# A fused attention and mixture-of-experts block on one Trainium2 core: the convolution beside attention, a new order of stages, fewer zeroed rows

## The chip, the cores and the metric

One core of one Trainium2 chip (trn2) runs the kernel. The metric is device microseconds from start to end of one launch. The kernel before took 661.65 us, the median of three runs from 658.75 to 671.98.

A core has five engines with a list of instructions each: TensorE (PE in the profile, its weight loads PEld), VectorE (DVE), ScalarE (ACT), GpSimd (POOL) and SyncE (SP), which here only starts DMAs. An engine runs its list strictly in order; the lists meet through semaphores.

## The reference

The input x is 8 batches of 1024 rows of 128 numbers. Each batch goes through an attention block and an expert block, both with a layer normalisation in front, a scale and a shift per batch (from a small "mod" product) and a gate behind:

```python
h = layernorm(x) * (1 + ca) + sa
q, k, v, o_gate = h @ Wq.T, h @ Wk.T, h @ Wv.T, h @ Wg.T      # 8 heads of 16; q and k get rotary embedding
num = q @ (k.T @ v) * scale + v.sum()                          # linear attention, per head
den = q @ k.sum() * scale + 1024
o = num / den + conv5(v, lepe_w) + lepe_b                      # 5 taps along the rows, per channel
x = x + ga * ((o * o_gate) @ Wo.T)
h = layernorm(x) * (1 + cb) + sb
gates = top 2 of softmax((h @ Wr + br) / 5), normalised        # 8 experts
x = x + gb * sum(gate_e * (gelu(h @ W1[e] + b1[e]) @ W2[e] + b2[e]))
```

## The kernel before

All numbers are float32. A batch passes through named stages, and every engine's list is made from one table. `AT` gives each stage a tick, `T` and `T_EXPERTS` (both 121) the shift from one batch to the next; `BY_TICK` sorts all stages of all batches, and `schedule` calls each engine's `stage` function in that order (lines 40 to 69). So the table alone decides what each engine does first. Attention of batch b + 2 or so runs beside the experts of batch b.

The stages, in the order of one batch:

- `load` (SP, line 268) brings x of a batch; `stat1`, `pow1`, `app1` normalise it (VectorE line 650, POOL lines 602 to 607, ScalarE line 484); `xT` transposes it (line 330).
- `qkv` (line 340) multiplies by Wq, Wk, Wv, in eight tiles; VectorE rotates q and k with two products with a table and a sum (lines 763 to 767). The table `rope_f` holds cosine and sine twice side by side, for q and for k.
- `vT`, `kv`, `qT`, `den`, `dn` are the linear attention (lines 347 to 379). `v_t` is v transposed, with two zero columns at either end. `dn` ends with the product of numerator and reciprocal denominator in `heads`, 512 columns at a time (line 785).
- `conv_0` to `conv_4`: five passes over all 1024 columns add the taps to `heads` (line 747). The first waits for both products.
- `gate`: both halves of h @ Wg (line 386). `out`: VectorE adds the bias and multiplies by the gate in one instruction a half (line 794), then TensorE projects (line 395).
- `stat2`, `pow2`, `app2`, `x1T`, `logit` (line 410): residual, second normalisation, transposes, router logits. `choose`, `soft`, `place` (lines 672 to 739) pick two experts a row on VectorE and compute each row's slot in a list sorted by expert, of 23 tiles of 128 rows. `prefix` (lines 419, 421) counts rows on TensorE between them.
- `scat_0` to `scat_7`: POOL writes the normalised rows to their slots in DRAM with 16 indirect DMAs (line 629). The DRAM buffer `x_sort` exists five times (`LAG`), and SP fills all five with zeros at the start, with 30 DMAs (line 310), since slots can stay empty. POOL's first scatter waits for all 30.
- `w`, `xg`: SP loads the weights of each tile's expert (line 277, a ring of 8) and the sorted rows, in groups of four tiles (line 286). `xsT`, `l1`, `l2`, `oev`, `ost`: transposes (line 434), first layer (line 446), gelu on ScalarE (line 563), second layer (line 457), eviction and store to DRAM. `l1` and `l2` go by couples of tiles, 12 a batch.
- `gat_0` to `gat_7`: POOL gathers each row's two expert outputs with 16 indirect DMAs (line 639). The first waits until all outputs of the batch are stored. `comb`, `b2`, `fin`, `store` (lines 814 to 826) weigh, add and store.

Attention has three PSUM banks, which its products take in turn (`USES`, `ORDER`, `owner_before`): a product waits until the one three places before it in TensorE's order has been read. So `kv` waits for the reader of the logits of another batch, VectorE's line 672, when `logit`, `vT` (two banks) and `kv` follow each other.

The order that results around the change, written as stage.batch: on VectorE `dn_1.0 conv_0.0 ... conv_4.0 stat1_0.1 stat1_1.1 out_0.0`; on POOL, in the middle, `scat_4.2 pow2.3 scat_5.2 gat_1.0 scat_6.2 scat_7.2 gat_2.0 ... gat_6.0 scat_0.3 scat_1.3 gat_7.0 scat_2.3 scat_3.3 pow1.5 gat_0.1`, two DMAs each; on TensorE `dn_0.3 xsT_0.1` at the start of the experts of batch 1.

Of the kernel before, what the change touches and what calls it, by code (L numbers as in the profile page):

```python
# [39 lines left out]
T, T_EXPERTS = 121, 121  # L40
AT = {"load": -108, "stat1_0": -11, "stat1_1": -9, "pow1": -4, "app1_0": -4, "app1_1": -4, "xT_0": 0,
# [3 lines left out]
      "app2_1": 130, "x1T_0": 130, "x1T_1": 133, "logit": 152, "choose": 155, "prefix": 176, "soft": 170,  # L45
# [14 lines left out]
EXPERTS = ("w", "xg", "xsT", "l1", "l2", "oev", "ost", "gat", "b2", "comb", "fin", "store")  # L60
BY_TICK = sorted((at + b * (T_EXPERTS if name.partition("_")[0] in EXPERTS else T), b, k, name)
                 for k, (name, at) in enumerate(AT.items()) for b in range(B))

def schedule(stage):
    for _, b, _, name in BY_TICK:
# [7 lines left out]
        "gate": lambda n: ["gate_0", "gate_1"], "kv": lambda n: ["kv"], "den": lambda n: ["den"],  # L73
# [14 lines left out]
def adaln_moe_kernel(nc, x, wqkvg, wo, wmod, c_t, lepe, w_route, b_route, w_all, b2, rope, consts, out):  # L88
    with ExitStack() as ctx:
# [14 lines left out]


# [7 lines left out]
        rope_f = sb("rope_f", [P, 2, J, 2 * D])  # L113
# [33 lines left out]
        rden_x = qk[:, 0:JC, :].rearrange("p j (h d) -> p (j h) d", d=DK)  # L147
        heads = sb("heads", [P, S])
# [23 lines left out]
        x_sort = [dram(f"x_sort{i}", (ROWS, D)) for i in range(LAG)]  # L172
# [740 lines left out]
```

## Time and profile before

| what | value |
|---|---|
| median of the runs (lowest to highest) | 661.65 us (658.75 to 671.98) |
| the profiled execution: its time, its span | 665.08 us, 663.3 us |
| busy: PE, PEld, DVE, ACT, POOL | 460.9, 381.5, 325.6, 294.5, 305.2 us |
| mean granted TensorE clock | 0.816 of full speed |
| indirect DMAs on POOL: scatters, gathers | 128 and 128 |
| DMA over the span | 110.37 MB, 166 GB/s |

The profile comes from one execution on the chip. Its span is the time from the first to the last instruction; the execution's own time is a little longer. Busy is the time in which an engine had an instruction at work. In the timeline a row begins with its start and its length in us, then engine, line, operation and shapes; x4 says how many instructions were merged, and the last bracket is the engine's idle time before them with what ended it. "remote" there means that the semaphore came at that time, though the instruction recorded as its cause had ended long before.

### The profile page before, as it was taken

The numbers are of one execution on the slowest core, as the hardware profiler recorded it, in microseconds if no ns is written. First come the engines' busy times: TensorE is split into PE (matmuls) and PEld (weight loads), VectorE is DVE, ScalarE is ACT, GpSimd is POOL, SyncE is SP. The second block draws the span as 40 slices with busy tenths as digits, with TensorE's granted clock in tenths as the row PEclk, the third lists the DMA queues.
The fourth block names the chain that finished last, engine by engine and source line by source line (L and its number), as shares of the span: only waits on it lengthen the run. The fifth ranks groups of instructions, "written<-read, shape, count | busy, mean of one in ns | idle before, by whom it ended". The sixth has DMA issues, their size and how long they took to land.

```text
span 663.3 us, 9845 instructions
## 1 busy us (share of the span) xinstructions
PE 460.9 (69%) x2808; PEld 381.5 (58%) x2808; DVE 325.6 (49%) x1031; ACT 294.5 (44%) x789; POOL 305.2 (46%) x325
## 2 busy tenths in 40 slices
PE   2757947999997588859983998599719622781811
PEld 1434736788785568658762875587618622671700
DVE  2557888856742477546761774376232300130143
ACT  1425425695683257615761565346603411451300
POOL 1103164560557164745574468535664472036063
PEclk9897869899897698968995899589865765795665
DMA  7971015686685467736872676367818532983422
GB/s 257 315 216 33 9 48 153 180 255 193 182 252 147 112 178 191 228 88 192 233 222 69 196 218 192 82 185 220 246 47 250 170 115 78 297 232 107 128 80 59
DMA packets 116886, 110.37 MB, mean 166 GB/s; under 512 B 10137, under 2 KB 88481, under 8 KB 116577
## 3 DMA queue, kind: packets, MB, share of 16 engines
q1 hardware_dynamic: 83888, 80.31, 43.0%
q0 software_dynamic: 8192, 16.79, 8.4%
q10 hardware_dynamic: 24752, 12.64, 6.3%
q8 instruction: 23, 0.38, 0.2%
q14 instruction: 31, 0.25, 0.1%
HBM read 77.52 MB, written 32.19 MB: 165 GB/s over the span
## 4 chain that ended last, share of the span: by engine, by line
PE 42%; another core or an unknown queue 21%; DVE 10%; issue 7%; ACT 6%; DMA 5%; SPq 4%; POOL 3%; ACTq 0%; POOLq 0%; DVEq 0%
PE ps_o L457 10%; PE ps_hid L446 7%; PE bank L340 4%; PE bank L374 3%; DMA wbuf<-in_w_all 3%; ACT hid L563 3%; PE ps_x L434 2%; PE bank L353 2%; PE bank L395 2%; SPq L276 2%; POOL og L639 2%; PE bank L368 2%; SPq L277 2%; DMA xg<-x_sort 2%
## 5 line engine op out<-in xcount | busy, mean ns | idle before, releaser
L629 POOL DMA_INDIRECT x_sort<-xn,slots x128 | 133.6, 1044 | 151.4 <-DVEq L730 116.0
L639 POOL DMA_INDIRECT og<-o_sort,slots x128 | 128.3, 1002 | 111.9 <-DMA o_sort<-o_s 49.8
L563 ACT ACTIVATE hid<-ps_hid,wbuf 128x128 f32<-128x128 f32 x368 | 105.7, 372 | 133.5 <-remote 80.1
L457 PE MATMUL ps_o<-wbuf,hid 128*128 128x128 f32 x736 | 113.0, 302 | 57.5 <-ACT o_s L571 36.9
L457 PEld LDWEIGHTS ps_o<-wbuf,hid 128*128 128x128 f32 x736 | 101.9, 213 | 62.4 <-ACT hid L563 37.8
L446 PE MATMUL ps_hid<-xs_t,wbuf 128*128 128x128 f32 x736 | 110.9, 297 | 21.0 <-ACT xs_t L553 15.8
L446 PEld LDWEIGHTS ps_hid<-xs_t,wbuf 128*128 128x128 f32 x736 | 101.0, 209 | 35.7 <-ACT xs_t L553 17.0
L814 DVE SCALAR_TENSOR_TENSOR u<-og,gate,ps_z 128x128 f32<-128x128 f32 x64 | 21.5, 337 | 133.0 <-PE ps_z L465 103.3
L340 PE MATMUL bank<-wqkvg_f,h 128*128 128x384 f32 x128 | 51.6, 525 | 6.6 <-ACT v L509 3.0
L553 ACT ACTIVATE xs_t<-ps_x,mod 128x512 f32<-128x512 f32 (+1 forms) x48 | 36.6, 764 | 39.3 <-PE ps_x L434 26.0
L747 DVE SCALAR_TENSOR_TENSOR heads<-v_t,lepe_f,heads 128x1024 f32<-128x1024 f32 x40 | 51.3, 1284 | 1.0
L763 DVE TENSOR_TENSOR qk_cos<-bank,rope_f 128x256 f32<-128x256 f32 x64 | 26.9, 420 | 50.5 <-PE bank L340 29.4
L602 POOL TENSOR_SCALAR shift<-mv 128x8 f32<-128x8 f32 x16 | 4.7, 293 | 78.1 <-DVE mv L655 78.0
L353 PE MATMUL bank<-v,qk 128*128 128x129 f32 x128 | 22.6, 349 | 25.1 <-DVE logit L672 25.1
L484 ACT ACTIVATE xn<-xs,shift,rstd 128x128 f32<-128x128 f32 x64 | 25.5, 488 | 31.4 <-POOL shift L607 31.4
L353 PEld LDWEIGHTS bank<-v,qk 128*128 128x128 f32 x128 | 21.7, 264 | 26.4 <-issue 26.4
L340 PEld LDWEIGHTS bank<-wqkvg_f,h 128*128 128x128 f32 x128 | 22.5, 200 | 22.3 <-ACT v L509 8.3
L434 PE MATMUL ps_x<-consts_f,xg 128*128 128x128 f32 x184 | 31.8, 299 | 3.8 <-DMA xg<-x_sort 3.8
L395 PE MATMUL bank<-wo_g,heads 128*128 128x128 f32 x128 | 20.2, 314 | 17.8 <-DVE heads L794 8.9
L571 ACT ACTIVATE o_s<-ps_o 128x512 f32<-128x512 f32 (+1 forms) x48 | 28.2, 588 | 7.2 <-remote 3.5
L465 PE MATMUL ps_z<-b_f,gates_t 64*128 64x512 f32 x32 | 20.2, 712 | 14.8 <-DVE u L817 14.8
L509 ACT ACTIVATE v<-bank 128x128 f32<-128x128 f32 x64 | 17.0, 283 | 28.9 <-DVE qk_sin L764 23.2
(121 smaller groups left out, 685.7 us busy)
## 6 DMA issues: line engine op xcount, KB each, us to landing
wbuf<-in_w_all SPq DMA_DIRECT2D x184, 257.0 KB
xg<-x_sort SPq DMA_DIRECT2D x40, 256.0 KB
o_sort<-o_s ACTq DMA_DIRECT2D x40, 256.0 KB
x_sort<-zero SPq DMA_DIRECT2D x25, 256.0 KB, 3.8
xs<-in_x SPq DMA_DIRECT2D x8, 512.0 KB
out<-y SPq DMA_DIRECT2D x16, 256.0 KB, 3.4
rope_f<-in_rope SPq DMA_DIRECT2D x1, 2048.0 KB, 10.8
x_sort<-xn,slots POOLq DMA_INDIRECT x128
```

What stands on the lines that cost most here:

```text
L340: pe.matmul(of(f"qkv_{j}", b)[:, 0:3 * D], h1[i][:, t], wqkvg_f[:, 0:3 * D], start=True, stop=True)\
L353: last = pe.matmul(of("kv", b)[:, 0:D + 1], qk[:, j, D:2 * D], v[:, j, :], start=(j == 0), stop=(j == J - 1))
L395: last = pe.matmul(of(f"out_{n}", b)[:, j * P:(j + 1) * P], heads[:, t * P:(t + 1) * P], wo_g[:, b, :], start=True, stop=True)
L434: last = pe.transpose(ps_x[:, t * P:(t + 1) * P], xg[k % XG_RING][:, t, :], ident)
L446: last = pe.matmul(ps_hid[k % 2][:, m % 2, h, :], wbuf[w % W_RING][:, h * P:(h + 1) * P], xs_t[g % XS_RING][:, t], start=True, stop=True)
L457: last = pe.matmul(ps_o[:, m % GROUP, :], hid[k % HID_RING][:, m % 2, h, :], wbuf[w % W_RING][:, HID + h * D:HID + (h + 1) * D], start=(h ...
L553: act.activation(xs_t[k % XS_RING][:, 0:many * P], ps_x[:, 0:many * P], ACT.Identity, bias=mod[:, 3, b:b + 1], scale=mod[:, 4, b:b + 1]).t ...
L563: last = act.activation(hid[k % HID_RING][:, m % 2, h, :], ps_hid[k % 2][:, m % 2, h, :], ACT.Gelu, bias=w[:, 2 * HID + h:2 * HID + h + 1])
L571: act.activation(o_s[k % O_RING][:, 0:many, :], ps_o[:, 0:many, :], ACT.Copy).then_inc(s_oe, 1)
L629: pool.indirect_dma_start(x_sort[b % LAG], bass.IndirectOffsetOnAxis(ap=at, axis=0), xn2[i][:, n, :], None).then_inc(s_scat[b % LAG], 16)
L639: pool.indirect_dma_start(og[:, k, n, :], None, o_sort[i], bass.IndirectOffsetOnAxis(ap=at, axis=0)).then_inc(s_gat[n], 16)
L747: dve.scalar_tensor_tensor(heads[:, :], v_t[:, k:k + S], lepe_f[:, k:k + 1], heads[:, :], ALU.mult, ALU.add)\
```

## The change

The convolution gets a tile of its own, `conv`. ScalarE writes the middle tap and the bias into it, straight from the PSUM bank of the transposed v; VectorE adds the other four taps as soon as `v_t` is there, and adds `conv` to `heads` half by half behind the product in `dn`. The gate is then a plain product, and each half's gate matmul is a stage of its own. The bank of the transposed v is free only after ScalarE's second reading.

The zeros come per buffer, as SP stages (`zero`) of the first four batches, six DMAs each; there are four DRAM buffers (`SORTS`) instead of five, and a batch's scatters wait for their own buffer's zeros, from batch 4 on for the transposes of the batch four before. The rope table holds one copy, read twice by a broadcast. Every batch has its own begin, in two lists, and all ticks are new.

```diff
-T, T_EXPERTS = 121, 121
-AT = {"load": -108, "stat1_0": -11, "stat1_1": -9, "pow1": -4, "app1_0": -4, "app1_1": -4, "xT_0": 0,
...
+BEGIN = [0, 167, 324, 487, 651, 815, 980, 1144]
+BEGIN_EXPERTS = [0, 164, 327, 492, 657, 819, 982, 1142]
+AT = {"load": -143, "zero": -36, "stat1_0": -97, "stat1_1": -90, "pow1": -51, "app1_0": -48, "app1_1": 7,
...
+      "qT": 116, "den": 127, "dn_0": 152, "dn_1": 158, "conv_0": 121, "conv_1": 125, "conv_2": 127,
+      "conv_3": 146, "gate_0": 168, "gate_1": 169, "out_0": 173, "out_1": 174, "stat2_0": 177, "stat2_1": 180,
...
+      "prefix": 266, "soft": 251, "place": 266, "gT": 346, "scat_0": 283, "scat_1": 285, "scat_2": 311,
+      "scat_3": 312, "scat_4": 315, "scat_5": 316, "scat_6": 318, "scat_7": 330, "w_0": 366, "w_1": 377,
...
+      "ost_4": 564, "ost_5": 582, "gat_0": 659, "gat_1": 677, "gat_2": 689, "gat_3": 715, "gat_4": 719,
+      "gat_5": 729, "gat_6": 744, "gat_7": 762, "b2_0": 682, "b2_1": 780, "fin_0": 770, "fin_1": 828,
...
+        SORTS = 4
...
-        rope_f = sb("rope_f", [P, 2, J, 2 * D])
+        rope_f = sb("rope_f", [P, 2, J, D])
...
-        rden_x = qk[:, 0:JC, :].rearrange("p j (h d) -> p (j h) d", d=DK)
-        heads = sb("heads", [P, S])
+        rden_x = sb("rden_x", [P, J * HEADS, DK])
+        heads, conv = sb("heads", [P, S]), sb("conv", [P, S])
...
-            READ[f"vT_{c}"] = [(s_vt, CH, c + 1)]
+            READ[f"vT_{c}"] = [(s_tap, CH, c + 1)]
...
+                elif kind == "zero" and b < SORTS:
+                    for g in range(GROUPS):
+                        first, last = g * GROUP, min((g + 1) * GROUP, TILES)
+                        sp.dma_start(x_sort[b][first * P:last * P, :].rearrange("(t p) d -> p t d", p=P),
+                                     zero[:, 0:(last - first) * D].rearrange("p (t d) -> p t d", d=D)).then_inc(s_zero[b], 16)
...
+                    for c in range(CH):
+
+                        act.activation(conv[:, c * CT:(c + 1) * CT], of(f"vT_{c}", b)[:, :], ACT.Identity,
+                                       bias=lepe_f[:, TAPS:TAPS + 1], scale=lepe_f[:, PAD:PAD + 1]).then_inc(s_tap, 1)
...
-                        if b == 0:
-                            pool.wait_ge(s_zero, 16 * LAG * GROUPS)
-                        if b >= LAG:
-                            pool.wait_ge(s_xsT, group(b - LAG + 1, 0))
+                        if b < SORTS:
+                            pool.wait_ge(s_zero[b], 16 * GROUPS)
+                        else:
+                            pool.wait_ge(s_xsT, group(b - SORTS + 1, 0))
...
-            def convolve(b, k):
-                if k > 0:
-                    dve.wait_ge(s_conv, TAPS * b + k)
-                dve.scalar_tensor_tensor(heads[:, :], v_t[:, k:k + S], lepe_f[:, k:k + 1], heads[:, :], ALU.mult, ALU.add)\
+            def convolve(b, n):
+                k = n + (n >= PAD)
+                if n > 0:
+                    dve.wait_ge(s_conv, (TAPS - 1) * b + n)
+                dve.scalar_tensor_tensor(conv[:, :], v_t[:, k:k + S], lepe_f[:, k:k + 1], conv[:, :], ALU.mult, ALU.add)\
...
+                    if n == 0:
+                        dve.wait_ge(s_conv, (TAPS - 1) * (b + 1))
+                    dve.wait_ge(s_attn, CH * b + n + 1)
+                    dve.tensor_tensor(heads[:, t], heads[:, t], conv[:, t], ALU.add).then_inc(s_sum, 1)
...
-                    dve.scalar_tensor_tensor(heads[:, t], heads[:, t], lepe_f[:, TAPS:TAPS + 1], of(f"gate_{n}", b)[:, :],
-                                             ALU.add, ALU.mult).then_inc(s_ot, 1)
+                    dve.tensor_tensor(heads[:, t], heads[:, t], of(f"gate_{n}", b)[:, :], ALU.mult).then_inc(s_ot, 1)
```

Sorted by the new ticks, the lists read: on VectorE `qkv_3.0 stat1_0.1 stat1_1.1 kv.0 conv_0.0 conv_1.0 den.0 conv_2.0 conv_3.0 dn_0.0 dn_1.0 out_0.0`, later `choose.0 soft.0 place.0 kv.1`; on POOL `scat_0.2 ... scat_7.2 gat_0.0 pow2.3 gat_1.0 ... gat_7.0 pow1.5 scat_0.3 ... scat_7.3 gat_0.1`; on TensorE `dn_1.0 xT_0.1 gate_0.0 gate_1.0 out_0.0 out_1.0 qkv_0.1`, `x1T_1.1 xsT_0.0 logit.1`, `logit.2 xsT_0.1 l1_11.0 ... vT.3 l1_1.1 prefix.2 ... kv.3`, and at the last projection `l1_6.5 out_0.7 out_1.7 xsT_4.5 l1_7.5`, where it was `l1_5.5 xsT_4.5 out_0.7 l2_4.5 out_1.7 l2_5.5 l1_6.5`; on SP `load.0 zero.0 load.1 zero.1 load.2 zero.2 load.3 w_0.0`.

## Rows read from the trace of the kernel before

**Rows 1.** The page's first part: busy us, share of the span, instructions.

```profile
PE 460.9 (69%) x2808; PEld 381.5 (58%) x2808; DVE 325.6 (49%) x1031; ACT 294.5 (44%) x789; POOL 305.2 (46%) x325
```

**Rows 2.** Windows: stretch, length; busy PE, PEld, DVE, ACT, POOL; PEclk; DMA share, GB/s.

```profile
0.00:118.00 118.00, 74.84 (x365) 53.85 (x365) 77.60 (x264) 44.31 (x108) 31.52 (x41) 0.87 0.50 149
102.00:118.80 16.80, 13.79 (x94) 11.16 (x95) 13.29 (x49) 9.23 (x25) 5.80 (x6) 0.99 0.51 153
118.00:462.00 344.00, 286.80 (x1864) 241.81 (x1864) 202.31 (x629) 194.84 (x526) 186.66 (x194) 0.87 0.64 181
```

**Rows 3.** Busy time in the seven rows of gathers, batches 0 to 6.

```profile
207.00:222.00 15.00, 5.40 (x24) 4.27 (x23) 0.90 (x2) 1.42 (x5) 9.52 (x10) 0.51 0.32 83
278.00:293.00 15.00, 6.68 (x36) 5.89 (x35) 3.94 (x15) 1.32 (x5) 9.75 (x10) 0.64 0.30 81
346.00:361.00 15.00, 3.21 (x15) 1.91 (x13) 1.47 (x4) 1.14 (x4) 9.54 (x10) 0.54 0.30 83
412.30:428.00 15.70, 7.37 (x34) 6.31 (x32) 3.50 (x7) 2.97 (x8) 10.01 (x11) 0.60 0.31 87
482.30:498.00 15.70, 0.93 (x9) 0.74 (x7) 6.85 (x29) 0.66 (x2) 9.52 (x10) 0.65 0.17 46
538.40:560.00 21.60, 0.74 (x3) 0.77 (x4) 0.00 (x0) 2.52 (x9) 11.54 (x13) 0.50 0.34 94
590.00:614.00 24.00, 7.43 (x48) 6.53 (x48) 0.00 (x0) 4.81 (x15) 15.13 (x16) 0.70 0.53 159
```

**Rows 4.** Busy time in a stretch of eight scatters and two gathers.

```profile
304.50:319.20 14.70, 14.13 (x89) 10.93 (x88) 11.01 (x22) 8.65 (x22) 11.89 (x10) 0.94 0.59 167
```

**Rows 5.** Timeline: the reading of the logits of batches 3 and 7.

```profile
222.01 0.23 DVE L672 TENSOR_TENSOR logit<-bank,br_f 128x64 f32<-128x64 f32 x1 [14.08 <-remote]
...
479.17 1.85 PE L410 MATMUL bank<-wr_f,h_t 128*128 128x8 f32 x16
...
482.38 0.98 POOL L639 DMA_INDIRECT og<-o_sort,slots  x1 [0.30 <-issue]
...
487.01 0.23 DVE L672 TENSOR_TENSOR logit<-bank,br_f 128x64 f32<-128x64 f32 x1 [16.23 <-remote]
```

**Rows 6.** Groups by line: shapes xcount, busy us, mean ns, idle time before.

```profile
L457 PE MATMUL ps_o<-wbuf,hid 128*128 128x128 f32 x736 | 113.0, 302 | 57.5 <-ACT o_s L571 36.9 <-issue 10.6 <-ACT hid L563 10.1
...
L747 DVE SCALAR_TENSOR_TENSOR heads<-v_t,lepe_f,heads 128x1024 f32<-128x1024 f32 x40 | 51.3, 1284 | 1.0
...
L503 ACT ACTIVATE h<-bank,mod 128x512 f32<-128x512 f32 x16 | 12.0, 772 | 4.0 <-PE bank L330 2.9 <-remote 0.8
...
L785 DVE TENSOR_TENSOR heads<-heads,bank 128x512 f32<-128x512 f32 x16 | 11.0, 688 | 14.2 <-ACT heads L533 9.5 <-PE bank L379 4.7
```

**Rows 7.** Timeline of the head: zeros, first gate, scatters, first expert transposes.

```profile
14.91 26.97 SPq L310 DMA_DIRECT2D x_sort<-zero  x30
...
48.97 0.87 DVE L650 BATCH_NORM_STATS2 stats<-xs 128x6 f32<-128x128 f32 x4
...
51.34 1.37 DVE L794 SCALAR_TENSOR_TENSOR heads<-heads,lepe_f,bank 128x512 f32<-128x512 f32 x2
...
79.58 1.23 POOL L629 DMA_INDIRECT x_sort<-xn,slots  x1 [18.41 <-DVEq L730]
...
85.14 1.01 POOL L629 DMA_INDIRECT x_sort<-xn,slots  x1 [0.30 <-issue]
86.46 1.02 POOL L629 DMA_INDIRECT x_sort<-xn,slots  x1 [0.31 <-issue]
...
105.78 0.63 PE L402 MATMUL bank<-consts_f,xn 128*128 128x128 f32 x4 [0.67 <-issue]
...
107.09 0.96 POOL L629 DMA_INDIRECT x_sort<-xn,slots  x1 [0.31 <-issue]
108.36 0.96 POOL L629 DMA_INDIRECT x_sort<-xn,slots  x1 [0.30 <-issue]
...
118.81 0.87 PEld L434 LDWEIGHTS ps_x<-consts_f,xg 128*128 128x128 f32 x4
```

More of the change, by code:

```diff
@@ L36 @@
 FAR = -3e38
-T, T_EXPERTS = 121, 121
-AT = {"load": -108, "stat1_0": -11, "stat1_1": -9, "pow1": -4, "app1_0": -4, "app1_1": -4, "xT_0": 0,
[3 rows of a table removed]
-      "app2_1": 130, "x1T_0": 130, "x1T_1": 133, "logit": 152, "choose": 155, "prefix": 176, "soft": 170,
[14 rows of a table removed]
+BEGIN = [0, 167, 324, 487, 651, 815, 980, 1144]
+BEGIN_EXPERTS = [0, 164, 327, 492, 657, 819, 982, 1142]
+AT = {"load": -143, "zero": -36, "stat1_0": -97, "stat1_1": -90, "pow1": -51, "app1_0": -48, "app1_1": 7,
[19 rows of a table added]
 EXPERTS = ("w", "xg", "xsT", "l1", "l2", "oev", "ost", "gat", "b2", "comb", "fin", "store")
-BY_TICK = sorted((at + b * (T_EXPERTS if name.partition("_")[0] in EXPERTS else T), b, k, name)
+BY_TICK = sorted((at + (BEGIN_EXPERTS if name.partition("_")[0] in EXPERTS else BEGIN)[b], b, k, name)
                  for k, (name, at) in enumerate(AT.items()) for b in range(B))
@@ L72 @@
         "qT": lambda n: ["qT_0", "qT_1"], "dn": lambda n: [f"num_{n}", f"rden_{n}"],
-        "gate": lambda n: ["gate_0", "gate_1"], "kv": lambda n: ["kv"], "den": lambda n: ["den"],
+        "gate": lambda n: [f"gate_{n}"], "kv": lambda n: ["kv"], "den": lambda n: ["den"],
         "logit": lambda n: ["logit"], "prefix": lambda n: ["prefix"], "gT": lambda n: ["gT"],
@@ L171, in adaln_moe_kernel @@
         owner = [sb(f"owner{i}", [1, TILES], I32) for i in range(LAG)]
-        x_sort = [dram(f"x_sort{i}", (ROWS, D)) for i in range(LAG)]
+        x_sort = [dram(f"x_sort{i}", (ROWS, D)) for i in range(SORTS)]
         o_sort = [dram(f"o_sort{i}", (ROWS, D)) for i in range(2)]
@@ L193, in adaln_moe_kernel @@
         s_mod_ps, s_mod, s_chain = sem("s_mod_ps"), sem("s_mod"), sem("s_chain")
-        s_gab_dram, s_gab, s_wog, s_zero = sem("s_gab_dram"), sem("s_gab"), sem("s_wog"), sem("s_zero")
+        s_gab_dram, s_gab, s_wog = sem("s_gab_dram"), sem("s_gab"), sem("s_wog")
+        s_zero = [sem(f"s_zero{i}") for i in range(SORTS)]
         s_tri = sem("s_tri")
@@ L203, in adaln_moe_kernel @@
         s_dens, s_rx, s_rT, s_nm = sem("s_dens"), sem("s_rx"), sem("s_rT"), sem("s_nm")
-        s_num, s_attn, s_conv, s_gate = sem("s_num"), sem("s_attn"), sem("s_conv"), sem("s_gate")
+        s_num, s_attn, s_tap, s_conv = sem("s_num"), sem("s_attn"), sem("s_tap"), sem("s_conv")
+        s_sum, s_gate = sem("s_sum"), sem("s_gate")
         s_ot, s_out, s_x1, s_xn2 = sem("s_ot"), sem("s_out"), sem("s_x1"), sem("s_xn2")
@@ L208, in adaln_moe_kernel @@
         s_slot, s_owner = sem("s_slot"), sem("s_owner")
-        s_scat = [sem(f"s_scat{i}") for i in range(LAG)]
+        s_scat = [sem(f"s_scat{i}") for i in range(SORTS)]
         s_wb = [sem(f"s_wb{i}") for i in range(W_RING)]
@@ L286, in stage @@
                     sp.dma_start(xg[k % XG_RING][:, 0:many, :],
-                                 x_sort[b % LAG][first * P:(first + many) * P, :].rearrange("(t p) d -> p t d", p=P))\
+                                 x_sort[b % SORTS][first * P:(first + many) * P, :].rearrange("(t p) d -> p t d", p=P))\
                         .then_inc(s_xg[k % XG_RING], 16)
@@ L306, in _ @@
             sp.wait_ge(s_set, SETS)
-            for i in range(LAG):
-                for g in range(GROUPS):
-                    first, last = g * GROUP, min((g + 1) * GROUP, TILES)
-                    sp.dma_start(x_sort[i][first * P:last * P, :].rearrange("(t p) d -> p t d", p=P),
-                                 zero[:, 0:(last - first) * D].rearrange("p (t d) -> p t d", d=D)).then_inc(s_zero, 16)
             schedule(lambda b, kind, n: None if (b, kind) == (0, "load") else stage(b, kind, n))
@@ L382, in stage @@
                 elif kind == "gate":
-                    for c in range(CH):
-                        t = slice(c * CT, (c + 1) * CT)
-                        bank_free(f"gate_{c}", b)
-                        pe.matmul(of(f"gate_{c}", b)[:, :], wqkvg_f[:, 3 * D:], h1[i][:, t], start=True, stop=True)\
-                            .then_inc(s_gate, 1)
+                    bank_free(f"gate_{n}", b)
+                    pe.matmul(of(f"gate_{n}", b)[:, :], wqkvg_f[:, 3 * D:], h1[i][:, n * CT:(n + 1) * CT], start=True,
+                              stop=True).then_inc(s_gate, 1)
                 elif kind == "out":
@@ L510, in stage @@
                 elif kind == "vT":
-                    if b >= 1:
-                        act.wait_ge(s_conv, TAPS * b)
+                    if b == 0:
+                        act.wait_ge(s_w["small"], 6 * 16)
+                    else:
+                        act.wait_ge(s_sum, CH * b)
                     for c in range(CH):
@@ L762, in stage @@
                         src = of(f"qkv_{j}", b)[:, 0:2 * D]
-                        dve.tensor_tensor(qk_cos[n % 2][:, j % 2, :], src, rope_f[:, 0, j, :], ALU.mult)
+                        cos, sin = (rope_f[:, k, j, :].unsqueeze(1).to_broadcast([P, 2, D]) for k in range(2))
+                        dve.tensor_tensor(qk_cos[n % 2][:, j % 2, :].rearrange("p (q d) -> p q d", q=2),
+                                          src.rearrange("p (q d) -> p q d", q=2), cos, ALU.mult)
                         dve.tensor_tensor(sides(qk_sin[n % 2][:, j % 2, :]), sides(src)[:, :, ::-1, :],
-                                          sides(rope_f[:, 1, j, :]), ALU.mult).then_inc(s_rot, 1)
+                                          sin.rearrange("p q (h m) -> p q h m", h=2), ALU.mult).then_inc(s_rot, 1)
                     dve.wait_ge(s_rot, J * b + 2 * n + 2)
@@ L874 @@
     cos, sin = (np.tile(f(angle), (1, HEADS)) for f in (np.cos, np.sin))
-    table = np.stack([np.concatenate([cos, cos] * 2, 1), np.concatenate([-sin, sin] * 2, 1)])
-    rope = table.reshape(2, J, P, 2 * D).transpose(2, 0, 1, 3)
+    table = np.stack([np.concatenate([cos, cos], 1), np.concatenate([-sin, sin], 1)])
+    rope = table.reshape(2, J, P, D).transpose(2, 0, 1, 3)
     scale = float(DK) ** -0.5
```

14 lines of the change are left out of this document (8 added, 6 removed), and 30 rows, old and new, of the table AT.

## The prediction

> **What bounds the kernel now.** I read the busy shares first, then busy time by stretch, then the rows of waits in the timeline, and last the groups by line for durations.
>
> The reader is to see three things. TensorE is the busiest engine, but at 460.9 us it fills only 69% of the span [rows 1]. By stretch it is busy 74.8 of the first 118 us and 286.8 of the 344 us in which attention and experts run together [rows 2]; that leaves 99.3 for the last 201 us, in which hardly more than experts run. So in the middle TensorE bounds the work (83%), and what is lost is 43 us in the head, 57 us in the middle and 102 us in the tail.
>
> The middle's loss has one place. POOL gathers the expert outputs with 16 indirect DMAs a batch (line 639). In each batch 10 or more of them follow each other without anything between, and in seven of the eight such rows everything else nearly stops [rows 3]: in the first four TensorE is idle 9.6, 8.3, 11.8 and 8.3 us, together 38.0 us for 40 gathers; in the three of the tail 14.8 (10 gathers), 20.9 (12) and 16.6 us (16). (The eighth, at the end, has no matmuls to stop.) In a stretch of eight scatters, in rows of four, and two gathers TensorE is idle 0.6 of 14.7 us [rows 4]. What stops is the signal, not only the work: the logit matmuls of batch 7 are recorded at 479.17 to 481.02, but VectorE, which waits for nothing else, starts on them at 487.01, 4.6 us into a row of gathers that begins at 482.38; in batch 3 it waits 14.08 us in the same place [rows 5]. Batch 3 and batch 7 are four periods apart there: (487.01 - 222.01) / 4 = 66.2 us a batch.
>
> **The change part by part.** The profiled execution took 665.08 us, 1.8 us over its span of 663.3, and the median of the runs is 661.65. The sum is made on the span; 1.8 is added at the end, and the profiled execution lies 3.4 us above the median, which I leave as noise. About 2% (13 us) is what a measurement of this kernel can tell from no change.
>
> *Convolution.* Removed per batch: one pass over 1024 columns, 1.28 us [rows 6], and the whole convolution leaves the stretch between the heads' product and the gate. Added on VectorE: two sums of 512 columns at the price of the product of that shape, 2 x 0.69 [rows 6], so VectorE's total stays (-1.28 + 1.38). Added on ScalarE: two activations from PSUM, priced at the nearest row (line 503, same shape, scale and bias), 2 x 0.77 = 1.5 us a batch [rows 6]; ScalarE is busy 194.8 of 344 us [rows 2], and its matmul partner has other work there, so I count 0 (at most 1.5 a batch in the first three batches, which have no experts beside them: 4.6). They hold the banks of the transposed v longer; the next user of the first one becomes kv, which in the head waits for VectorE anyway: 0.
>
> In the head, where the path is attention alone, the gate of batch 0 starts at 51.34 [rows 7] after five passes (6.4 us) and the statistics of batch 1 (from 48.97, so 2.4 us). After the change four passes and those statistics go into VectorE's idle time ahead of the product; in their place stand the two sums, 1.4 us. That is 6.4 + 2.4 - 1.4 = 7.4 us sooner for batch 0.
>
> *Order in the head.* The table puts logits, softmax and places of batch 0 in one piece (choose, soft, place), so its scatters start about 7 us sooner than 79.58, and all sixteen follow at 1.27 us, instead of being cut by two normalisations, which let the last one start at 108.36 only [rows 7]. Ready then: 72.5 + 16 x 1.27 = 93 instead of 109.3. TensorE's list, though, has the experts' first transposes of batch 0 behind x1T of batch 1, which lay at 105.78 [rows 7]; that comes some 4 us sooner (the 7.4, less the 3 to 4 us by which POOL, now full of scatters until 93, is late for the second normalisation of batch 1). So the experts start at about 102 instead of 118.81 [rows 7]. What that is worth is the TensorE idle time that they can fill there, 16.8 - 13.8 = 3.0 us [rows 2], plus the 4. **Head: -7** (bounds: 0, if TensorE's list has no more to give, and -17, the whole shift).
>
> *Zeros, rope, load.* The 30 zero stores occupy SP for 26.97 us from 14.91, 0.9 each, and hold back the loads of x [rows 7]. Now 24 remain, six per buffer, each before the next load; batch 0's scatters wait for six only. SP's fourth set of six (5.4 us) lands between the weight loads of tiles 8 and 9 of batch 0, with eight tiles loaded ahead: 0, or up to 5.4 if the ring runs dry there. Scatters of batch 4 and on now wait for the transposes of the batch four before, done a period earlier: 0. The rope table arrives before its first use either way: 0. Both stores of a batch move ahead of later weights; what each waits for is queued ahead of that use on VectorE: 0.
>
> *Gate per half, first transposes of the next batch ahead of the gate.* Same instructions; in the middle TensorE has expert work between them: 0.
>
> *POOL's order.* Here I expect the loss. Before, the first four gathers of a batch stand in pairs between scatters, and ten are in a row. In the new table gather 0 follows the scatters, then comes the second normalisation of the next batch, then 14 gathers in a row (parts 1 to 7). Each of batches 0 to 3 gets four more gathers in the row that stops TensorE. Price: 38.0 / 40 = 0.95 us a gather [rows 3], so 4 x 4 x 0.95 = **+15.2**. Batches 4 and 5 get 14 and 16 instead of 10 and 12; in the tail the loss does not grow with the row (12 gathers cost 20.9, 16 cost 16.6), so I take 0 there (bounds 0 and 4 x 1.48 + 4 x 1.74 = 12.9). Bounds of the whole: 0 (a row costs what it costs, however long) and 28.
>
> The same order makes 16 scatters in a row. Under load the trace shows rows of four only, at almost no cost [rows 4]. I take 0 because that is the nearest row; the upper bound is the gathers' price, 16 x 0.95 for six batches.
>
> The Trainium skill has a rule that speaks against scatters beside the convolution (SBUF — State Buffer, § Who interferes with whom): a VectorE instruction with two SBUF inputs takes the port that GpSimd reads through, and the other one blocks. Here the row says otherwise: beside the convolution passes of batch 1 two scatters start 1.32 us apart, against 1.27 without them [rows 7]. By the row 16 scatters lose 0.8 us on an engine that is not the bound; by the rule each could wait for a whole pass.
>
> *Tail.* At the last batch's output projection the new list has one couple of tiles more behind it: 2 x 8 matmuls at 113.0 / 92 = 1.2 us a group of eight [rows 6], so **-2.5**.
>
> Sum: 663.3 - 7 + 15.2 - 2.5 = 669.0, and with the 1.8 us around the span 670.8. On the median's scale it is 667.4; I forecast **669**.
>
> **The rivals.**
>
> *Rows cost a fixed amount (chance 0.24).* The mechanism: the stop is one wait of the attention chain behind each row, not a price per gather, so four more gathers in it are worth nothing. (The Trainium skill, SBUF — State Buffer, § Who interferes with whom, says that a DMA cannot slow a compute engine, which points the same way.) For it: ten gathers cost between 8.3 and 14.8 us, and twelve more than sixteen. Against it: the stop ends each time just behind the row's last gather [rows 3]. Then the sum is 663.3 - 7 - 2.5 = 653.8, with 1.8 655.6.
>
> *The stop goes with the order (chance 0.20).* Behind the logits kv waits for the bank that VectorE frees when it reads them; in the new list prefix stands between and kv follows the transposed v instead. If that wait, not the gathers, held TensorE, then the first four rows give back their 38.0 us: 655.6 - 38 = 618. For it: the instruction that waits longest in each stop is that logit read [rows 5]. Against it: the row of batch 6, in which no attention runs, stops TensorE 16.6 us as well [rows 3].
>
> *Long rows of scatters stop TensorE too (slower, chance 0.18).* The place is the run of 16 scatters of batches 1 to 6, the price a gather's. It decides from the point where a row passes the eight that the head shows without harm: 8 x 0.95 = 7.6 us a batch, six batches, +46 on the forecast: 715. For it: rows of gathers take some 3 us until TensorE stops, so short rows of scatters prove little. Against: scatters write no SBUF.
>
> **How the numbers follow.** Forecast 0.38, the rivals 0.24, 0.20 and 0.18. The likeliest one's own range is 656 to 683, from its bounds. The border of 2% around 661.65 is 648.4 and 674.9. The forecast gives 0.26 to no change and 0.12 to slower; the fixed price 0.16 and 0.08 to faster; the other two are faster and slower whole. Faster 0.28, the same 0.42, slower 0.30. The range 635 to 705 reaches a good part into both outer cases and leaves out about 0.2.
>
> **What would show it.** Right: gathers in rows of 14, TensorE idle 12 us or more in each; logit reads 68 to 72 us apart; the gate of batch 0 at about 44; the experts' first transposes at about 102; rows of 16 scatters with TensorE busy over 90%. Wrong: a row of 14 with no more idle time than one of ten (the first rival); no stop at all in the middle (the second); TensorE idle in the second half of a row of scatters (the third); or weights missing at a couple of tiles, in which case SP's list, which I priced at 0, is the cause.

## The result: slower by 6.5%, and where the time came from

The changed kernel takes 703.99 us (median of 10 runs, 694.72 to 709.12) against 660.89 for the kernel before in the same runs: ratio 1.0647, 95% interval 1.0585 to 1.0709. Ratios and their intervals, here and below, leave out runs more than 1.5% above the fastest of their kernel, so a ratio can differ a little from that of the medians. The profiled execution has a span of 699.1 us, 35.8 more than before.

The page's first part, and busy time by stretch (columns as in [rows 1, 2]), of the changed kernel:

```profile
PE 480.1 (69%) x2808; PEld 400.9 (57%) x2808; DVE 325.7 (47%) x1039; ACT 304.6 (44%) x805; POOL 299.2 (43%) x325
...
0.00:118.00 118.00, 84.33 (x410) 63.20 (x410) 82.17 (x292) 56.20 (x134) 37.80 (x47) 0.86 0.44 133
118.00:462.00 344.00, 262.87 (x1622) 224.23 (x1622) 175.32 (x547) 175.40 (x470) 166.10 (x179) 0.82 0.59 166
```

Of the 35.8 us, 16.6 are idle time of TensorE (699.1 - 480.1 = 219.0 against 202.4 by [rows 1]) and 19.2 are busy time of the same 2808 matmuls: the granted clock fell from 0.87 to 0.82 in the middle [rows 2]. The traces give two levels of it, 1.0 and 0.5 of full speed, and a matmul of the second expert layer takes 280 ns on the mean at the one and 430 at the other in the changed kernel; 208 of the 736 start at 0.5, where 115 did before (my own count). The head is better than before (84.3 us busy in the first 118, against 74.8). The loss is in the middle: 1622 matmuls in 344 us in place of 1864.

VectorE's reading of the logits gives the pitch; in the timeline (start, duration, ..., idle time before and what ended it) batches 0, 3 and 7 stand at:

```profile
62.88 0.23 DVE L682 TENSOR_TENSOR logit<-bank,br_f 128x64 f32<-128x64 f32 x1 [0.63 <-PE bank L414]
...
238.23 0.23 DVE L682 TENSOR_TENSOR logit<-bank,br_f 128x64 f32<-128x64 f32 x1 [6.37 <-PE bank L414]
...
534.68 0.23 DVE L682 TENSOR_TENSOR logit<-bank,br_f 128x64 f32<-128x64 f32 x1 [13.43 <-remote]
```

Before they stood at 70.03, 222.01 and 487.01 [rows 5, and the same view for batch 0]. So batch 0 is 7.2 us sooner, the next three batches lose 23.4 us together and the four after them 31.4 (74.1 us a batch against 66.2, 7.8 to 7.9 more each). Behind the last logits 164.4 us are left in place of 176.3. The experts are one group of eight further there (188 matmuls of the second layer still to come, 196 before); what makes up the rest of these 11.9 us I have not found. -7.2 + 23.4 + 31.4 - 11.9 = 35.7.

Busy time in the rows of POOL's indirect DMAs, first the 16 scatters of batches 2 to 6 (in batches 2, 3 and 5 two gathers follow them in the same row), then the 14 gathers of batches 0 to 4, last the 32 DMAs in a row near the end:

```profile
172.00:197.00 25.00, 14.24 (x105) 13.37 (x104) 7.34 (x15) 9.46 (x26) 18.80 (x18) 0.81 0.58 164
248.00:274.00 26.00, 19.35 (x128) 16.50 (x127) 13.66 (x31) 12.30 (x34) 19.45 (x18) 0.85 0.61 172
322.60:344.00 21.40, 16.51 (x100) 14.10 (x98) 6.65 (x16) 7.73 (x21) 16.08 (x16) 0.84 0.53 152
397.20:422.20 25.00, 18.42 (x118) 16.73 (x117) 11.94 (x28) 11.39 (x30) 19.14 (x18) 0.81 0.60 173
473.00:494.00 21.00, 15.20 (x87) 12.58 (x87) 6.44 (x16) 5.40 (x15) 15.72 (x16) 0.69 0.46 134
...
213.00:232.00 19.00, 12.29 (x72) 9.96 (x71) 10.24 (x38) 7.93 (x24) 14.23 (x16) 0.82 0.60 167
288.00:307.00 19.00, 12.09 (x71) 9.76 (x69) 9.09 (x31) 7.94 (x24) 14.23 (x16) 0.82 0.58 167
362.60:381.20 18.60, 10.56 (x69) 8.33 (x67) 11.20 (x40) 8.80 (x27) 14.40 (x17) 0.93 0.64 182
437.40:456.00 18.60, 12.75 (x73) 10.31 (x71) 7.68 (x19) 7.93 (x24) 14.12 (x16) 0.85 0.51 146
514.30:532.40 18.10, 11.30 (x66) 10.39 (x65) 0.70 (x2) 8.40 (x23) 13.65 (x15) 0.71 0.72 212
...
543.00:584.20 41.20, 9.43 (x65) 8.03 (x63) 7.35 (x20) 5.40 (x15) 31.05 (x32) 0.66 0.42 120
```

Length less PE's busy time: the rows of scatters now cost TensorE 10.8, 6.7, 4.9, 6.6 and 5.8 us, where scatters had cost hardly anything [rows 4]; the row of batch 1, at 114.50 to 136.80, costs 6.9 more (PE is busy 15.45 of 22.30). The rows of 14 gathers cost 6.7, 6.9, 8.0, 5.9 and 6.8 us: less, not more, than the rows of ten had [rows 3]. The row of 32 costs 31.8.

What happens in such a row is to be seen in the timeline. This is the end of the scatters of batch 2:

```profile
185.49 1.06 PE L450 MATMUL ps_hid<-xs_t,wbuf 128*128 128x128 f32 x8
...
187.84 0.60 ACT L581 ACTIVATE o_s<-ps_o 128x512 f32<-128x512 f32 x1 [5.87 <-remote]
...
193.20 0.96 POOL L639 DMA_INDIRECT x_sort<-xn,slots  x1 [0.30 <-issue]
194.47 0.99 POOL L649 DMA_INDIRECT og<-o_sort,slots  x1 [0.30 <-issue]
195.76 0.95 POOL L649 DMA_INDIRECT og<-o_sort,slots  x1 [0.30 <-issue]
196.99 1.14 ACT L573 ACTIVATE hid<-ps_hid,wbuf 128x128 f32<-128x128 f32 x4 [6.93 <-remote]
...
198.19 2.07 PE L461 MATMUL ps_o<-wbuf,hid 128*128 128x128 f32 x8 [11.64 <-issue]
```

The matmuls that ScalarE waits for are over at 186.55 at the latest, yet it starts at 196.99, 0.28 us after POOL's last DMA of the row has ended. Then TensorE, which waits for ScalarE, starts at 198.19.

To see whether that is so everywhere I took the semaphore events of each trace between 118 and 540 us: for every recorded increase, the time since the last end of an instruction that carries it. This is my own count from the trace, no view of the profile (some increases and a few instructions are missing from it, and the ends of matmuls are modelled):

```
kernel                      TensorE: signals  >1 us late  >4 us late    VectorE and ScalarE, >1 us late
before                               331         99          31              3 of 610
changed                              322         89          54              2 of 588
e3 (rests, rows of 4)                322         57           0              0 of 578
e4 (before, rests, rows of 4 or 6)   313         46           1              0 of 585
e5 (rests in scatters)               322         63          19              1 of 629
e6 (rests in gathers)                326         90          38              0 of 566
e7 (short rests)                     317         84          48              2 of 594
e8 (rows of 8)                       334        113          29              0 of 618
e9 (old order, rests)                309         33           2              0 of 594
e10 (half the bytes)                 329         86          52              3 of 616
e11 (short rests, every two)         287          2           0              0 of 593
e12 (as e3, not in the last batch)   332         60           0              0 of 574
```

Only TensorE's signals are late; VectorE's and ScalarE's arrive 0.01 us after their instruction (median), in rows and outside. In the kernel before, by the place of the arrival in a row, the median lateness is at most 0.03 us at the first three DMAs, 0.9 at the fourth and 2.1 at the seventh; the eight signals from the eleventh to the sixteenth are 5.2 to 10.7 late. So the lateness builds up within a row. It does so for both kinds: in the long rows of the changed kernel two signals at the twelfth DMA are 7.1 late (median) among scatters and two 7.2 among gathers.

The same count shows more. While a row of the kernel before runs, the late signals come one at a time: of the 39 gaps between one and the next, 36 lie within 0.1 us of a multiple of 0.72. Behind a row of 14 or more most of those still due come within 0.2 us of each other, 2 to 3 us after the last DMA has ended. So signals queue up while POOL starts DMAs. A kernel with fewer signals should then suffer less, but no run tried that.

And with that the kernel before reads otherwise than I had read it. Its list, in the timeline of POOL:

```profile
196.39 1.11 POOL L629 DMA_INDIRECT x_sort<-xn,slots  x1 [0.18 <-issue]
197.80 0.96 POOL L629 DMA_INDIRECT x_sort<-xn,slots  x1 [0.30 <-issue]
199.07 0.99 POOL L639 DMA_INDIRECT og<-o_sort,slots  x1 [0.30 <-issue]
...
205.77 0.96 POOL L629 DMA_INDIRECT x_sort<-xn,slots  x1 [0.30 <-issue]
207.04 0.98 POOL L639 DMA_INDIRECT og<-o_sort,slots  x1 [0.30 <-issue]
...
218.35 0.95 POOL L639 DMA_INDIRECT og<-o_sort,slots  x1 [0.30 <-issue]
```

My "row of ten gathers" is the end of a row of 18: two scatters, two gathers, four scatters, ten gathers, 0.3 us apart. What I took for harmless rows of four scatters are rows of up to ten DMAs. In batches 0 to 4 the kernel before has one such row of 18 each (and shorter ones, up to ten), the changed kernel a row of 16 or 18 and one of 14. Theory A of the experiments is this reading.

### The profile page after: what moved, and what is told of

It is laid out like the page before. It is cut to its first block, busy times and chain, and to the rows that moved or that the text cites. A ratio compares the mean times of both kernels' runs of the same rounds, so it can differ in the third digit from the quotient of the medians.

```text
span 699.1 us, 9885 instructions
## 1 busy us (share of the span) xinstructions
PE 480.1 (69%) x2808; PEld 400.9 (57%) x2808; DVE 325.7 (47%) x1039; ACT 304.6 (44%) x805; POOL 299.2 (43%) x325
## 3 DMA queue, kind: packets, MB, share of 16 engines
q0 software_dynamic: 8192, 16.79, 8.1%
## 4 chain that ended last, share of the span: by engine, by line
PE 43%; another core or an unknown queue 21%; DVE 9%; issue 9%; ACT 8%; POOL 5%; DMA 2%; SPq 1%; POOLq 0%; ACTq 0%; DVEq 0%
PE ps_o L461 11%; PE ps_hid L450 9%; PE ps_x L438 3%; PE bank L414 3%; ACT hid L573 3%; PE bank L346 3%; POOL x_sort L639 2%; ACT xn L488 2%; PE bank L390 2%; POOL og L649 2%; PE bank L359 2%; PE ps_z L469 2%; PE bank L399 2%; DVE qk_cos L775 2%
## 5 line engine op out<-in xcount | busy, mean ns | idle before, releaser
L461 PE MATMUL ps_o<-wbuf,hid 128*128 128x128 f32 x736 | 123.1, 323 | 100.3 <-issue 60.0
L461 PEld LDWEIGHTS ps_o<-wbuf,hid 128*128 128x128 f32 x736 | 110.6, 231 | 115.7 <-issue 69.8
L450 PE MATMUL ps_hid<-xs_t,wbuf 128*128 128x128 f32 x736 | 114.6, 305 | 8.1 <-issue 6.4
L450 PEld LDWEIGHTS ps_hid<-xs_t,wbuf 128*128 128x128 f32 x736 | 107.2, 220 | 18.1 <-issue 14.8
L414 PE MATMUL bank<-wr_f,h_t 128*128 128x8 f32 x128 | 25.4, 336 | 28.0 <-ACT h_t L547 26.6
L414 PEld LDWEIGHTS bank<-wr_f,h_t 128*128 128x128 f32 x128 | 24.7, 296 | 30.2 <-ACT h_t L547 26.9
L758 DVE SCALAR_TENSOR_TENSOR conv<-v_t,lepe_f,conv 128x1024 f32<-128x1024 f32 x32 | 40.2, 1258 | 0.4
L798 DVE TENSOR_TENSOR heads<-heads,bank 128x512 f32<-128x512 f32 x16 | 11.0, 686 | 60.7 <-ACT heads L543 31.6
L438 PE MATMUL ps_x<-consts_f,xg 128*128 128x128 f32 x184 | 36.1, 327 | 4.6 <-DMA xg<-x_sort 3.4
L438 PEld LDWEIGHTS ps_x<-consts_f,xg 128*128 128x128 f32 x184 | 27.7, 176 | 5.7 <-DMA xg<-x_sort 3.8
```

Source lines behind the costliest of these rows:

```text
L414: last = pe.matmul(of("logit", b)[:, j * E:(j + 1) * E], h2_t[:, j * P:(j + 1) * P], wr_f[:, :], start=True, stop=True)
L438: last = pe.transpose(ps_x[:, t * P:(t + 1) * P], xg[k % XG_RING][:, t, :], ident)
L450: last = pe.matmul(ps_hid[k % 2][:, m % 2, h, :], wbuf[w % W_RING][:, h * P:(h + 1) * P], xs_t[g % XS_RING][:, t], start=True, stop=True)
L461: last = pe.matmul(ps_o[:, m % GROUP, :], hid[k % HID_RING][:, m % 2, h, :], wbuf[w % W_RING][:, HID + h * D:HID + (h + 1) * D], start=(h ...
L758: dve.scalar_tensor_tensor(conv[:, :], v_t[:, k:k + S], lepe_f[:, k:k + 1], conv[:, :], ALU.mult, ALU.add)\
```

## The experiments

Each ratio is against runs of the kernel before on the same chip (medians 677.2 us for e1 to e4, 679.17 for e5 to e8, 666.78 for e9 to e12); across these groups, and with the 703.99 us above, ratios are the safer thing to compare.

**POOL's order alone, both ways.** e1 gives the changed kernel POOL's old list (`POOL_AT` holds the old table's entries for POOL's stages), e2 the kernel before the new one:

```diff
+POOL_BY_TICK = sorted((at + b * 121, b, k, name) for k, (name, at) in enumerate(POOL_AT.items()) for b in range(B))
...
-            schedule(stage)
+            for _, b, _, name in POOL_BY_TICK:
+                kind, _, n = name.partition("_")
+                stage(b, kind, int(n) if n else 0)
```

> The changed kernel; only POOL's list stands in the order of the kernel before (its tables for pow, scat and gat). Theory A (the length of a row of POOL's indirect DMAs, scatters and gathers counted together, sets the loss: TensorE's semaphore signals come later with every DMA of a row, and the change makes two rows of 14 to 18 in a batch out of one of 18 and some shorter ones): rows go back to 18, 10, 4 in a batch and the time to 645 to 670 (ratio 0.98 to 1.015). Rival B (the new order of the other engines, SP's zeros and loads, or the convolution on ScalarE costs the 40 us): 690 to 705, as with the whole change.

> The kernel before; only POOL's list stands in the order of the changed kernel. Theory A: two long rows in a batch, ratio 1.03 to 1.07 (680 to 707). Rival B: the order of POOL alone changes nothing, ratio 0.99 to 1.02. The prediction's price (0.95 us for each of four more gathers in a row, nothing for scatters): ratio 1.02.

Measured: e1 741.54 us, ratio 1.0963 (1.0894 to 1.1032); e2 762.44 us, 1.1215 (1.1105 to 1.1326). Both miss every expectation. POOL's list can't be exchanged alone: it waits, in order, for the other engines, whose order was not exchanged. In e2 the first row of scatters stands behind the first normalisation of batch 2 (`pow1`), whose statistics VectorE's old list makes later:

```profile
91.83 0.24 POOL L610 TENSOR_SCALAR shift<-mv 128x8 f32<-128x8 f32 x1 [31.37 <-DVE mv L665]
...
94.87 1.23 POOL L637 DMA_INDIRECT x_sort<-xn,slots  x1 [0.61 <-issue]
```

So neither says anything about rows; e9 comes back to e1.

**Rests.** The next two leave every order as it is and break the rows: after each fourth DMA POOL does a power of eight columns (1.67 us) that nobody reads.

```diff
+            def rest(n):
+                if n % 2 == 1:
+                    rests.append(n)
+                    pool.tensor_tensor(idle[:, len(rests) - 1, :], eps_ln[:, :], minus_half[:, :], ALU.pow)
...
                         pool.indirect_dma_start(x_sort[b % SORTS], bass.IndirectOffsetOnAxis(ap=at, axis=0), xn2[i][:, n, :],
                                                 None).then_inc(s_scat[b % SORTS], 16)
+                    rest(n)
...
                                                 bass.IndirectOffsetOnAxis(ap=at, axis=0)).then_inc(s_gat[n], 16)
+                    rest(n)
```

> The changed kernel; after every fourth indirect DMA POOL raises an 8-column tile to a power (1.67 us, result unused), so that no row is longer than four. Theory A: TensorE's signals come less than 2.5 us late anywhere, the idle time in the rows falls from 170 us to under 80, time 630 to 670 (ratio 0.95 to 1.01) although POOL works 107 us more. Rival B: the rows don't matter, POOL's 107 us either vanish or delay the experts: 695 to 760 (ratio 1.05 to 1.15).

> The kernel before with the same rest after every fourth indirect DMA. Theory A: the rows of 18, 24 and 16 fall into rows of four, time 600 to 640 (ratio 0.91 to 0.97). Rival B: ratio 1.00 to 1.10, since nothing is gained and POOL has 107 us more to do. A third way: the lateness is not of the row but of POOL's DMAs in all, so that a rest only moves it: ratio 0.99 to 1.02.

Measured: e3 593.86 us, ratio 0.8787 (0.8731 to 0.8843); e4 604.03 us, 0.8904 (0.8837 to 0.8972). By the ratio both are better than theory A had it (0.95 and 0.91 at best). The page and the middle of e3:

```profile
PE 443.2 (75%) x2808; PEld 368.6 (62%) x2808; DVE 327.2 (55%) x1039; ACT 303.2 (51%) x805; POOL 416.9 (70%) x389
...
118.00:462.00 344.00, 295.10 (x2037) 254.58 (x2036) 213.41 (x666) 211.12 (x567) 278.38 (x254) 0.92 0.73 206
```

POOL works 117.7 us more and the kernel is 107 us shorter in span. TensorE does 2037 matmuls in the 344 us in place of 1622, and 36.9 of the us are the clock's (480.1 to 443.2 busy). And without long rows the changed kernel no longer loses: 593.86 / 604.03 = 0.983, four runs each from 593.14 to 595.92 and from 598.55 to 605.38. These 10 us are under the 2% that I count as a difference, and some rows of e4 are six long, so that the rest of the change is worth them is likely but not shown.

**Which rows.** e5 rests in the scatters only, e6 in the gathers only (one of the two `rest(n)` lines is left out).

> The changed kernel with the 1.67 us rest after every fourth scatter; the gathers stay in rows of 14 and 16. Theory A (both kinds of rows hold TensorE's signals back alike): the rows of scatters lose their 40 us of idle time, those of gathers keep theirs: 635 to 670 (ratio 0.94 to 1.01 against the kernel before). Rival C (only rows of gathers hold them back, as the prediction had it): 695 to 715, nothing gained. Rival D (the rests help because the scatters are what is late): 590 to 610.

> The changed kernel with the rest after every fourth gather; the scatters stay in rows of 16. Theory A: 620 to 660 (ratio 0.92 to 1.00), the rest of the gain. Rival C: 590 to 605, all of it. Rival D: 690 to 705.

Measured: e5 630.21 us, ratio 0.9297 (0.9241 to 0.9352), a little better than theory A had it; e6 647.4 us, 0.9407 (0.935 to 0.9465), as theory A had it. Either kind of row is worth more than the whole loss of 6.5%; C and D fall. In the middle of e5 and of e6:

```profile
118.00:462.00 344.00, 292.13 (x1951) 252.19 (x1950) 208.36 (x651) 200.74 (x544) 235.97 (x225) 0.88 0.68 194
```

```profile
118.00:462.00 344.00, 279.77 (x1816) 234.71 (x1815) 195.57 (x607) 190.67 (x517) 209.93 (x211) 0.87 0.65 183
```

Breaking either kind makes the changed kernel faster than the kernel before. But long rows with gathers in them were there before, and those of gathers cost less now; the rows of 16 scatters are new. With them broken (e5) the gathers may stand 14 in a row and the change still gains. So I read the loss as the price of a second long row in each batch. That is an inference from e5 and e6: a run that adds one long row to the kernel before and changes nothing else was not made, and e2, meant for that, doesn't show it.

**How long a break, how long a row.** e7 has an addition in place of the power (`ALU.add`), e8 the power after each eighth DMA (`n % 4 == 3`).

> The changed kernel; after every fourth indirect DMA an addition of eight columns (some 0.2 us) in place of the power. Theory A with a backlog (the lateness grows some 0.6 us with each DMA and drains only while POOL starts none): a break of 0.5 us drains little, 670 to 700. If any other instruction between two DMAs were enough: 590 to 610.

> The changed kernel with a rest of 1.67 us after every eighth indirect DMA instead of every fourth. Theory A with a backlog: signals up to 4 us late at the end of each eight, 615 to 650. If only rows past eight were harmful: 590 to 600. If the number of rests made the gain (half as many): 640 to 655.

Measured: e7 704.62 us, just over the 670 to 700 expected, ratio 1.03 (1.0235 to 1.0365), by the ratio about half of what the changed kernel loses; e8 622.4 us, 0.9182 (0.9128 to 0.9236), as expected. The addition of 0.2 us in e7,

```profile
187.72 0.96 POOL L647 DMA_INDIRECT x_sort<-xn,slots  x1 [0.30 <-issue]
188.70 0.21 POOL L625 TENSOR_TENSOR idle<-eps_ln,minus_half 128x8 f32<-128x8 f32 x1
189.08 0.98 POOL L647 DMA_INDIRECT x_sort<-xn,slots  x1 [0.16 <-issue]
```

leaves 0.40 us between two DMAs in place of 0.30, and 48 signals more than 4 us late where the changed kernel has 54; in e3 the power leaves 1.88, and none. Rows of eight with the long break leave 29. So an instruction in between is not enough, and rows of eight are not harmless: it goes by how much has built up and how long it may drain. (The addition and the power differ in kind as well as in length; I take the length to be what counts.)

**What builds up, and the list of e1 again.** e9 is e1 with the rests of e3. e10 moves 64 of the 128 numbers of each row and leaves out the other half of the columns; the tile for the gathered rows, `og`, is filled with zeros once at the start:

```diff
-                        pool.indirect_dma_start(x_sort[b % SORTS], bass.IndirectOffsetOnAxis(ap=at, axis=0), xn2[i][:, n, :],
+                        pool.indirect_dma_start(x_sort[b % SORTS].rearrange("r (h d) -> (r h) d", h=2), bass.IndirectOffsetOnAxis(ap=at, axis=0), xn2[i][:, n, 0:D // 2],
...
-                        pool.indirect_dma_start(og[:, k, n, :], None, o_sort[i],
+                        pool.indirect_dma_start(og[:, k, n, 0:D // 2], None, o_sort[i].rearrange("r (h d) -> (r h) d", h=2),
```

> The changed kernel with POOL's list in the order of the kernel before (as in e1) and the 1.67 us rest after every fourth indirect DMA (as in e3). If the loss of e1 came from rows of DMAs: 0.87 to 0.91 against the kernel before. If it came from a list of POOL that doesn't fit the lists of the other engines (scatters of a batch held behind a normalisation that is due later): it stays, 0.95 to 1.05.

> The changed kernel; each indirect DMA moves 128 rows of 64 elements in place of 128 rows of 128, so half of the columns are left out of the scatters and of the gathers. Their number, their rows and their order stay. If the lateness comes with each DMA that POOL starts (its issue, 128 rows each): ratio 1.04 to 1.08, as the changed kernel. If it comes with the bytes moved: 0.93 to 1.00.

Measured: e9 701.88 us, ratio 1.0548 (1.046 to 1.0636): signals are late no more (2 of 309 over 4 us), yet more than half of the loss of e1 stays, a little above the range given for a list that doesn't fit. So it is the list. POOL waits for a normalisation that the other engines have later, with scatters behind it:

```profile
322.23 0.24 POOL L618 TENSOR_SCALAR shift<-mv 128x8 f32<-128x8 f32 x1 [16.59 <-DVE mv L682]
...
325.02 1.10 POOL L652 DMA_INDIRECT x_sort<-xn,slots  x1 [0.17 <-issue]
```

That this wait accounts for all of it was not tried. e10: 698.47 us, by the medians 698.47 / 666.78 = 1.048, in the range given for the starts of DMAs (1.04 to 1.08) and far from that for the bytes. The bytes of POOL's queue did fall, by half, and the signals are as late (52 over 4 us). The line of the queue in the changed kernel, and in e10:

```profile
q0 software_dynamic: 8192, 16.79, 8.1%
```

```profile
q0 software_dynamic: 8192, 8.40, 5.2%
```

So the lateness doesn't come with the bytes. What is left is the start of each DMA or its 128 rows; the number of DMAs (256) and of packets (8192) is the same in both kernels, so e10 doesn't separate the two.

**A better version.** e11 rests after every second DMA with a power of four columns (1.09 us on the mean), e12 as e3; neither rests in the last batch's gathers.

> The changed kernel; a rest after every second indirect DMA, with a power of four columns (about half of 1.67 us), none in the gathers of the last batch. If TensorE's signals are late only from the third or fourth DMA of a row on and a break of about 1.2 us drains two of them: 0.84 to 0.88. If a break has to be longer than that (as 0.5 us after four did little in e7): 0.90 to 1.00.

> The changed kernel with the rests of e3 (1.67 us after every fourth indirect DMA), none in the gathers of the last batch, beside which no expert work is left. If the last gathers are on the path that sets the end, 8 rests go: 10 to 14 us less than e3, ratio 0.855 to 0.87. If the combination on VectorE sets the end anyway: as e3, 0.875 to 0.885.

Measured: e11 614.85 us, ratio 0.9236 (0.9152 to 0.932); e12 584.4 us, 0.8789 (0.8721 to 0.8856). In e11 two signals of 287 are over 1 us late, so the first branch had the signals right and the time wrong (0.84 to 0.88): by the ratio it is slower than e3. POOL itself has become late. From 265 to 335 us the waits (engine, line, total, times, longest) are led by ScalarE waiting for POOL's normalisations, which stand behind rests:

```profile
ACT xn L489 <- POOL shift L618: 14.3, 2, 7.4
```

The sixteen rests of a batch take 16 x 1.09 us and its 32 DMAs 32 x 1.27; with two normalisations of 2.3 us that is 62.7 us of a pitch of 64.2. That POOL is the bound is read from this sum and the waits, not from a run. For e12 the ratio says "as e3"; its own time is 9.5 us shorter, but the kernel before was shorter by as much in these runs. From the last expert matmul to the end it is 42.0 us against 46.4 in e3; a gain of the whole kernel isn't shown. e3 and e12 are 12% faster than the kernel before, e11 8%.

## Why the prediction was right, and where it failed

The time, 703.99, lies inside the range (635 to 705), one microsecond from its upper end. The likeliest case gave 669, though, some 7 us over the kernel before where 43 were measured, and took them from the wrong rows; slower by more than 2% had a chance of 0.30 only.

- **Head, -7: right.** Batch 0's gate was to start at about 44 and the scatters to be done at 93, the experts' transposes to start at about 102. In the timeline of the changed kernel:

```profile
44.16 1.33 DVE L812 TENSOR_TENSOR heads<-heads,bank 128x512 f32<-128x512 f32 x2
...
71.33 1.23 POOL L639 DMA_INDIRECT x_sort<-xn,slots  x1 [6.48 <-DVEq L740]
...
92.14 0.96 POOL L639 DMA_INDIRECT x_sort<-xn,slots  x1 [0.30 <-issue]
...
100.33 0.87 PEld L438 LDWEIGHTS ps_x<-consts_f,xg 128*128 128x128 f32 x4
```

- **Gathers, +15.2: wrong.** "Each of batches 0 to 3 gets four more gathers in the row that stops TensorE", at 0.95 us each, was the sum's largest term. The rows of 14 cost 34.3 us in five batches, where the rows of ten had cost 52.8 [rows 3]. The price was divided over ten gathers, but the row had 18 DMAs: at the ninth, where the ten gathers begin, signals are already 2.0 us late (median of eight). For the same reason the "some 3 us" until a row of gathers stops TensorE were no constant: from the first of the ten gathers to the last matmul before the stop it is 0.85 to 6.25 us, from the first DMA of the row of 18 always 11 to 17. The first rival had the size right (nothing for the length of a gather row), for another reason.
- **Scatters, 0: the step that failed.** "Under load the trace shows rows of four only [...] I take 0 because that is the nearest row." The rows of four were parts of rows of ten, still short of what hurts [rows 4]. The six rows of batches 1 to 6 cost 34.7 + 6.9 = 41.6 us, 6.9 a row. The third rival had put 7.6 us on a batch, for six batches; the upper bound that I named, the gathers' price for all 16, is 15.2. With its +46 and without the gathers' +15.2 and the tail's -2.5 the sum is 663.3 - 7 + 46 + 1.8 = 704.1; the profiled execution took 700.9. The agreement is partly luck: I counted idle time alone, and over half of the loss is longer matmuls at the lower clock.
- **Tail, -2.5: not told apart.** The experts are one group of matmuls further at the last logits, as the term had it, but the stretch behind them is shorter by 11.9 us for more reasons than that; from the start of the last expert matmul to the end it is 34.1 us against 34.2 before.
- **Zeros, loads, rope, convolution on ScalarE, gate per half: 0, right as far as seen.** TensorE waited 1.6 us for weights at the first layer in the whole run. The others were not tried one by one; together with the head they cost nothing that e3 and e4 show.
- **Scatters beside the convolution, 0.8 us a batch: right in size, though read from a mild row.** The convolution's passes are hardly longer inside a row of scatters (1262 ns on the mean of 24, 1245 outside), but scatters are longer beside them. Two passes of batch 2 run from 174.03 to 176.63, and the scatter that starts with them takes 2.03 us:

```profile
174.13 2.03 POOL L639 DMA_INDIRECT x_sort<-xn,slots  x1 [0.30 <-issue]
176.46 1.01 POOL L639 DMA_INDIRECT x_sort<-xn,slots  x1 [0.30 <-issue]
```

  In the whole changed kernel 35 scatters beside a pass are followed by the next DMA after 1.50 us on the mean, 89 others after 1.29 (my own count). That is some 7 us of POOL in all, 0.9 a batch, an estimate from these two means; that the passes are the cause was not tried. The rule of the Trainium skill that I had weighed (SBUF — State Buffer, § Who interferes with whom), by which the two engines block each other, agrees with the longest of them, a wait of most of a pass, and not with the mean.
- **The second rival (the stop goes with the order) fell:** the reading of the logits still waits 6.37 and 13.43 us in batches 3 and 7, and nothing was given back.

The chances were the weak part: the third rival got 0.18 by "scatters write no SBUF", a reason about data, when the bytes turned out not to count (e10).

## What to carry to other kernels

In this kernel indirect DMAs that POOL starts back to back delay TensorE's signals more the longer the row is. So look at the whole row, gathers and scatters together, and try a break without DMAs after every few (here 1.88 us after four), as long as POOL isn't itself the bound: it was worth 12% here, and with it the change no longer loses. When a consumer starts long after the matmul that it waits for has ended ("remote"), see what POOL does at that time before you look for a wait in the program. Lists that were made together for all engines can't be exchanged for one.

## What the runs showed of the hardware that I had not expected

TensorE's semaphore signals reach the other engines up to 15 us after the matmul that carries them while POOL starts indirect DMAs 0.3 us apart, and those of VectorE and ScalarE do not (0.01 us). It does not go with the DMAs' bytes (e10). A gap of 0.40 us after four hardly helps (e7), 1.26 us after two removes it (e11), 1.88 us after four leaves nothing over 4 us (e3). The Trainium skill (SBUF — State Buffer, § Who interferes with whom) says that a DMA never contends with a compute engine; the convolution's passes are hardly longer beside the rows (1262 ns against 1245), so the runs don't speak against it, but a program in which TensorE must signal after every few matmuls stops all the same.

The ends of matmuls are modelled, but their starts tell that TensorE itself goes on. In the kernel before, VectorE reads the logits of batch 7 at 487.01 [rows 5]; by then TensorE, which runs its list in order, has started 19 later matmuls, the last eight of them here:

```profile
482.17 1.06 PE L457 MATMUL ps_o<-wbuf,hid 128*128 128x128 f32 x8
```

So the logits' matmuls themselves don't seem to be what takes 6 us longer. Whether it is the signal alone or also the result in PSUM, and where in the chip TensorE's signals meet POOL's DMAs, these traces can't tell.
